# The second product of eight tiles as seven half-size products (one level of Strassen, in Winograd's form)

**Profile.** The page is one execution under the profiler, slowest core; times in us unless marked ns, Lnnn a source line. Parts: engine busy times, 40 slices in busy tenths (PEclk is TensorE's granted clock), DMA queues, the critical chain, the costliest instruction groups (busy, mean ns, idle before and its releaser), DMA issues.

```text
span 1867.2 us, 24544 instructions; the slowest of 8 cores (1861.9 to 1867.2 us)
## 1 busy us (share of the span) xinstructions
PE 1831.5 (98%) x8432; PEld 898.1 (48%) x8528; DVE 837.8 (45%) x1073; ACT 686.6 (37%) x857; POOL 224.5 (12%) x483
## 2 busy tenths in 40 slices
PE   5999999999999999999999999999999999999998
PEld 3554445454454544445444454544545445454453
DVE  6756455474455455376323134435344443223232
ACT  5785014032250523505225053442524425053240
POOL 2000134101213122000000001101011010000000
PEclk9999999999999999999999999999999999999999
DMA  8656455494415245284311215426153260402101
GB/s 260 209 168 229 132 163 162 130 246 123 154 39 165 102 121 161 46 228 139 107 52 46 101 46 138 111 58 169 23 146 103 57 156 8 130 23 80 57 1 45
DMA packets 114769, 216.34 MB, mean 116 GB/s; under 512 B 65733, under 2 KB 65830, under 8 KB 114650
## 3 DMA queue, kind: packets, MB, share of 16 engines
q1 hardware_dynamic: 102554, 171.55, 32.3%
q0 software_dynamic: 12096, 43.22, 7.9%
HBM read 158.12 MB, written 41.94 MB: 107 GB/s over the span
## 4 chain that ended last, share of the span: by engine, by line
PE 96%; issue 2%; DVE 1%; DVEq 1%; ACT 0%; DMA 0%; POOL 0%; POOLq 0%; ACTq 0%
PE K L592 47%; PE K L608 44%; PE K L707 2%; PE K L623 1%; PE K L624 1%; PE K L719 0%; PE K L696 0%; PE K L573 0%; DMA pring<-x 0%; PE K L675 0%; PE K L674 0%; DVEq L1043 0%; DVEq L753 0%; ACT g L1092 0%; DVE preb L848 0%
## 5 line engine op out<-in xcount | busy, mean ns | idle before, releaser
L608 PE MATMUL K<-s2T,g 128*128 128x512 fp8e4 x3904 | 850.0, 379 | 1.9 <-DVE tmp L823 1.9
L592 PE MATMUL K<-xn_a,s1T 128*128 128x512 bf16 x3750 | 839.0, 380 | 7.2 <-DVE xn_a L794 1.2
L1092 ACT ACTIVATE g<-K,b1c_s,alpha 128x512 bf16<-128x512 f32 x512 | 396.0, 774 | 644.6 <-PE K L592 633.1
L592 PEld LDWEIGHTS K<-xn_a,s1T 128*128 128x128 fp8e4 x3840 | 435.0, 113 | 400.7 <-issue 9.2
L608 PEld LDWEIGHTS K<-s2T,g 128*128 128x128 bf16 x3904 | 381.0, 98 | 463.5 <-issue 6.0
L823 DVE SCALAR_TENSOR_TENSOR tmp<-K,alpha 128x512 f32<-128x512 f32 x96 | 66.3, 690 | 307.7 <-PE K L608 307.6
L837 DVE TENSOR_TENSOR preb<-preb,K 128x512 f32<-128x512 f32 x64 | 43.8, 685 | 301.4 <-PE K L624 301.4
L848 DVE SCALAR_TENSOR_TENSOR preb<-preb,rstd,gamma_rep 128x1024 f32<-128x1024 f32 x64 | 82.0, 1281 | 163.7 <-POOL rstd L470 163.7
L1110 ACT ACTIVATE xnb<-xbr,stt 128x1024 bf16<-128x1024 f32 x56 | 67.9, 1235 | 124.4 <-DMA xbr<-x 70.8
L1143 ACT ACTIVATE preb<-zbuf,stt 128x1024 f32<-128x1024 f32 x48 | 59.3, 1235 | 119.2 <-DMA zbuf<-x 115.7
L477 POOL DMA_DIRECT2D out<-zbuf x55 | 31.2, 568 | 518.2 <-DVE zbuf L831 465.5
(11 more groups left out here) (157 smaller groups left out, 728.7 us busy)
## 6 DMA issues: line engine op xcount, KB each, us to landing
pring<-x SPq DMA_DIRECT2D x75, 512.0 KB, 3.8
xbr<-x SPq DMA_DIRECT2D x56, 512.0 KB, 5.3
out<-zbuf POOLq DMA_DIRECT2D x55, 512.0 KB, 3.2
wreg<-opwz SPq DMA_DIRECT2D x64, 384.0 KB, 5.7
zbuf<-x SPq DMA_DIRECT2D x48, 512.0 KB, 4.5
wreg<-w2t SPq DMA_DIRECT2D x32, 512.0 KB, 4.5
wreg<-w1t SPq DMA_DIRECT2D x16, 512.0 KB, 5.2
out<-pring POOLq DMA_DIRECT2D x16, 512.0 KB, 5.8
```

Of the source, the lines that this page charges most:

```text
L592: mm = t_.matmul(bank[:, :], s1v[:, m, :, c], src[:, 512 * c: 512 * (c + 1)], start=(c == 0), stop=(c == 7))
L608: mm = t_.matmul(bank[:, :], gsrc[:, 512 * k + 128 * j: 512 * k + 128 * (j + 1)], s2T[:, D * k + 512 * hf: D * k + 512 * (hf + 1)], start= ...
L1092: s.activation(g_of(t)[:, 512 * m: 512 * (m + 1)], KB[q % 3][:, :], AF.Gelu, bias=b1c[:, m: m + 1], scale=alpha1[:, m: m + 1]).then_inc(ac ...
```

**Old kernel.**

| | us |
|---|---|
| time, median of 3 runs | 1868.89 (1866.37 to 1869.1) |
| time of the profiled execution | 1868.7 |
| span of its slowest core | 1867.2 |
| spans of the eight cores | 1861.9 to 1867.2 |
| PE busy | 1831.5 (98%) |
| DVE busy | 837.8 (45%) |
| ACT busy | 686.6 (37%) |
| POOL busy | 224.5 (12%) |

**Task.**

```python
xn = _layernorm(x, axis=-1)
x = x + _L0_attn_ref(xn, ...) + _L0_ffn_ref(xn, w1, b1, w2, b2)

def _binarize(w):
    alpha = jax.lax.stop_gradient(jnp.mean(jnp.abs(w), axis=1, keepdims=True))
    bw = alpha * jnp.sign(w)
    return w + jax.lax.stop_gradient(bw - w)

def _L0_ffn_ref(x, w1, b1, w2, b2):     # 65,536 rows, D = 1024, H = 4096
    bw1 = _binarize(w1)
    h = jnp.einsum('bsd,hd->bsh', x, bw1) + b1
    h = jax.nn.gelu(h, approximate=False)
    bw2 = _binarize(w2)
    out = jnp.einsum('bsh,dh->bsd', h, bw2) + b2
    return out
```

**Change tried.** In tiles 8 to 15 the second product is seen as a 2x2 block product: rows r and 2+r of the tile's four groups of 128, the hidden values in halves, the output columns in halves. For r = 0 and 1 seven products of 16 matmuls (`win`) take the place of eight, in the order M1, M4, M2, M5, M7, M6, M3. Three sums of signs (T1, T2, T4) go to new fp8 tiles laid over free space, a fourth takes the place of a quarter of s2T; all are made once, by 16 VectorE operations within the first product of tile 8 (`signs_sum`). The four sums of activations are made in place in g0 by VectorE for each r (`win_head`, `win_c11`), 128 x 2048 bf16 elements each. The products are joined by VectorE through two f32 tiles (`vsum`, `asum`). T4 takes the third slot of the ring in `pring`, which so has two; with that, loads, stores and the attention steps of tiles 0 to 3 are put in another order, the last of the four groups of rows into the following tile's first product.

The diff, without the lines that only rename, count or allot semaphores:

```diff
+W0 = 8
+
+W_PE = ("M1", "M4", "M2", "M5", "M7", "M6", "M3")
+W_BANK = ({"P": 3, "R": 4, "X": 7, "Q": 0}, {"P": 1, "R": 2, "X": 3, "Q": 4})
+W_ACC = {"M1": "P", "M2": "P", "M4": "R", "M7": "R", "M5": "X", "M3": "X", "M6": "Q"}
+
...
 XN_AT = {0: 0, 5: 1, 14: 2, 21: 3}
 SQ_AT = {8: 0, 15: 1, 22: 2, 29: 3}
 LIE_AT = {3: 0, 10: 1, 17: 2, 24: 3}
+
+XN_D = {1: -1, 3: 0, 7: 1, 14: 2, 21: 3}
+SQ_D = {3: -1, 8: 0, 15: 1, 22: 2, 29: 3}
+LIE_D = {5: 0, 10: 1, 17: 2, 24: 3}
...
+def groups(t):
+
+    return (0, 1, 2, 3) if t <= W0 else (0, 2, 1, 3)
+
+
+def behind(t):
+    return 9 <= t - 1 < 9 + NDEF
+
+
+def place(t, at_d, at, m):
+
+    k = (at_d if behind(t) else at).get(m)
+    if k is None or t < NDEF:
+        return None
+    return (t - 10, 3) if k < 0 else (t, groups(t)[k])
+
...
+    T1 = over(wreg, "T1", [128, 16 * 512], FP8, 0)
+    T2 = over(wreg, "T2", [128, 16 * 512], FP8, 16384)
+    T4 = [over(acc, "T4a", [128, 8 * 512], FP8, 0), over(pring, "T4b", [128, 8 * 512], FP8, 8192)]
+
+    vsum = over(g1, "vsum", [128, 512], F32, 30720)
+    asum = over(cbz, "asum", [128, 512], F32, 0)
+    assert nc.lookup_mloc(cbT).addr == nc.lookup_mloc(cbz).addr + 1024
+
     KB = [ctx.enter_context(nc.psum_tensor(f"K{i}", [128, 512], F32)) for i in range(8)]
...
     def xslot(t, j):
         if t < NDEF:
-            e = (4 * t + j) % 3
+            e = (4 * t + j) % 2
             return pring[:, D * e: D * (e + 1)]
         return zbuf[:, D * j: D * (j + 1)]
...
-                sy.wait_ge(st_d[e % 3], 16 * (e // 3))
+            if e >= 2:
+                sy.wait_ge(st_d[e % 2], 16 * (e // 2))
             else:
                 sy.wait_ge(dve_acc, NGRP)
             sy.dma_start(out=xslot(d, j),
-                         in_=x_h[512 * d + 128 * j: 512 * d + 128 * (j + 1), :]).then_inc(ld_d[e % 3], 16)
+                         in_=x_h[512 * d + 128 * j: 512 * d + 128 * (j + 1), :]).then_inc(ld_d[e % 2], 16)
...
+                if NDEF - 1 <= t < NTILE - 1 and u in (4, 6):
+                    z_load(t + 1, groups(t + 1)[u // 2 - 2])
+                if 9 <= t < 9 + NDEF and u == 7:
                     def_load(t - 9, 3)
-                if NDEF - 1 <= t < NTILE - 1 and u in (4, 6):
-                    z_load(t + 1, u // 2 - 2)
 
...
             else:
-                g.wait_ge(dve_y, 8 * (t - NDEF) + 2 * j + 2)
+                g.wait_ge(dve_y, 8 * (t - NDEF) + (4, 8, 3, 7)[j])
             g.dma_start(out=out_h[512 * t + 128 * j: 512 * t + 128 * (j + 1), :],
                         in_=ystage(t, j)).then_inc(st[j], 16)
 
...
+                        in_=ystage(t, 1)[:, 512 * hf: 512 * hf + 512]).then_inc(st[1], 16)
+            if hf == 0:
+                store(t, 3)
+        for j in (0, 2, 3):
             g.wait_ge(st[j], 16 * NTILE)
-        g.wait_ge(st[3], 16 * NTILE + 16)
-        for e in range(3):
-            g.wait_ge(st_d[e], 16 * len(range(e, 4 * NDEF, 3)))
+        g.wait_ge(st[1], 16 * NTILE + 16)
+        for e in range(2):
+            g.wait_ge(st_d[e], 16 * len(range(e, 4 * NDEF, 2)))
...
+        def win(t, r, p):
+
+            w = 14 * (t - W0) + 7 * r
+            q = 8 * (t - W0) + 4 * r
+            bank = KB[W_BANK[r][W_ACC[p]]]
+            if p == "M1" and r == 0:
+                if t == W0:
+                    t_.wait_ge(dve_ev, 8 * W0)
+                else:
+                    t_.wait_ge(dve_w, w)
+            if p == "M4" and t == W0 and r == 0:
+                t_.wait_ge(dve_t, 3)
+            if p == "M2":
+                t_.wait_ge(dve_w, w + 1)
+            if p == "M5":
+                t_.wait_ge(dve_s, q + 1)
+                if r == 1:
+                    t_.wait_ge(dve_w, w - 4)
+            if p == "M7":
+                t_.wait_ge(dve_s, q + 2)
+                t_.wait_ge(dve_w, w + 2)
+                if t == W0 and r == 0:
+                    t_.wait_ge(dve_t, 4)
+            if p == "M6":
+                t_.wait_ge(dve_s, q + 3)
+                if r == 1:
+                    t_.wait_ge(dve_w, w - 1)
+            if p == "M3":
+                t_.wait_ge(dve_s, q + 4)
+                t_.wait_ge(dve_w, w + 4)
+            for k in range(16):
+
+                kk = k if p in ("M1", "M6", "M7") else 16 + k
+                row = r if p in ("M1", "M6", "M2", "M3") else 2 + r
+                if r == 0 and p in ("M1", "M4"):
+                    t_.wait_ge(act_gelu, h1_seq(t, kk) + 1)
+                if p in ("M1", "M2"):
+                    mov = s2T[:, D * kk: D * kk + 512]
+                elif p in ("M7", "M3"):
+                    mov = s2T[:, D * kk + 512: D * kk + 1024]
+                elif p == "M4":
+                    mov = T4[k // 8][:, 512 * (k % 8): 512 * (k % 8 + 1)]
+                else:
+                    mov = (T1 if p == "M5" else T2)[:, 512 * k: 512 * (k + 1)]
+                mm = t_.matmul(bank[:, :], g0[:, 512 * kk + 128 * row: 512 * kk + 128 * (row + 1)], mov,
+                               start=(k == 0 and p in ("M1", "M4", "M5", "M6")),
+                               stop=(k == 15), skip_group_check=True)
+            mm.then_inc(pe_w, 1)
 
...
                 if t == 2 and m < 3:
                     t_.wait_ge(dve_ev, 6)
+                if t > W0 and m == 0:
+
+                    t_.wait_ge(dve_w, 14 * (t - W0) - 1)
                 h1(t, m)
-                if t >= NDEF and m in LIE_AT:
-                    lie(t, LIE_AT[m])
+                tj = place(t, LIE_D, LIE_AT, m)
+                if tj:
+                    lie(*tj)
+            if t >= W0:
+                for r in range(2):
+                    for i in range(7):
+                        if 9 <= t < 9 + NDEF and i in (2, 5):
+                            lie(t - 9, 2 * r + i // 4)
+                        win(t, r, W_PE[i])
+                continue
             for u in range(8):
                 if t in MEAN_AT and u == MEAN_AT[t]:
                     mean_rows(t // 4)
                 if t in CHAIN_AT and 0 <= u - CHAIN_AT[t] < 5:
                     chain(t // 4, u - CHAIN_AT[t])
-                if 9 <= t < 9 + NDEF and u % 2 == 1:
-                    lie(t - 9, u // 2)
                 o2_unit(t, u)
 
...
+        g0v = g0[:].rearrange("p (k r c) -> p k r c", r=4, c=128)
+        s2v = s2T[:].rearrange("p (k h c) -> p k h c", h=2, c=512)
+        T1v = T1[:].rearrange("p (k c) -> p k c", c=512)
+        T2v = T2[:].rearrange("p (k c) -> p k c", c=512)
+        T4v = [a[:].rearrange("p (k c) -> p k c", c=512) for a in T4]
+
+        def signs_sum(which, c):
+
+            k = slice(4 * c, 4 * c + 4)
+            kk = slice(16 + 4 * c, 20 + 4 * c)
+            if which == 1:
+                if c == 0:
+                    v.wait_ge(pe_fin, 2)
+                i_ = v.tensor_tensor(T1v[:, k, :], s2v[:, k, 1, :], s2v[:, k, 0, :], ALU.subtract, saturate=False)
+            if which == 2:
+                i_ = v.tensor_tensor(T2v[:, k, :], s2v[:, kk, 1, :], T1v[:, k, :], ALU.subtract, saturate=False)
+            if which == 4:
+                i_ = v.tensor_tensor(T4v[c // 2][:, 4 * (c % 2): 4 * (c % 2) + 4, :], s2v[:, kk, 0, :], T2v[:, k, :],
+                                     ALU.subtract, saturate=False)
+            if which == 3:
+                if c == 0:
+                    v.wait_ge(pe_o2, 8 * W0)
+                i_ = v.tensor_tensor(s2v[:, k, 1, :], s2v[:, kk, 1, :], s2v[:, k, 1, :], ALU.subtract, saturate=False)
+            if c == 3:
+                i_.then_inc(dve_t, 1)
+            v.drain()
+
+        def zpart(j, hf):
+            return zbuf[:, D * j + 512 * hf: D * j + 512 * hf + 512]
+
+        def into_z(j, hf, y):
+
+            s = slice(512 * hf, 512 * hf + 512)
+            v.tensor_tensor(y, y, alpha2[:, s], ALU.mult)
+            v.drain()
+            v.tensor_tensor(zpart(j, hf), zpart(j, hf), y, ALU.add).then_inc(dve_y, 1)
+
+        def win_head(t, r):
+
+            w = 14 * (t - W0) + 7 * r
+            K = [KB[W_BANK[r][c]] for c in "PRXQ"]
+            a11, a21 = g0v[:, 0:16, r, :], g0v[:, 0:16, 2 + r, :]
+            a12, a22 = g0v[:, 16:32, r, :], g0v[:, 16:32, 2 + r, :]
+            v.wait_ge(pe_w, w + 1)
+            v.tensor_copy(vsum[:, :], K[0][:, :]).then_inc(dve_w, 1)
+            v.wait_ge(pe_w, w + 2)
+            v.tensor_copy(asum[:, :], K[1][:, :]).then_inc(dve_w, 1)
+            v.tensor_tensor(a22, a21, a22, ALU.add).then_inc(dve_s, 1)
+            v.drain()
+            v.tensor_tensor(a21, a11, a21, ALU.subtract).then_inc(dve_s, 1)
+            v.drain()
+            v.tensor_tensor(a11, a22, a11, ALU.subtract).then_inc(dve_s, 1)
+            v.drain()
+
+        def win_c11(t, r):
+            w = 14 * (t - W0) + 7 * r
+            y = tmp[:, 512 * r: 512 * (r + 1)]
+            a11, a12 = g0v[:, 0:16, r, :], g0v[:, 16:32, r, :]
+            v.wait_ge(pe_w, w + 3)
+            v.tensor_tensor(a12, a12, a11, ALU.subtract).then_inc(dve_s, 1)
```

(152 more changed lines are left out.)

**Forecast.** TensorE was taken to bound the kernel wherever the change acts. Savings of 20 and 3.5 us, less 8 us in tiles 9 to 12 and 1 us at the end, gave about 15 us saved: 1854 us, between 1836 and 1871.

**After the run.** The kernel now needs 3.2% more time.

The changed kernel takes 1929.55 us against 1868.64 us (medians of four executions each): 1.0325 times as long, 95% interval 1.0305 to 1.0346. The profiled execution took 1928.1 us, its slowest core's span is 1926.6 us.

The account below looks back on a forecast made before the run.

Parts of the forecast that it names:

- TensorE bounds the kernel: Second products, tiles 8 to 15: 32 of 256 matmuls fewer, 7.0 us a tile, 56 us in all if TensorE never waits.
- tiles 13 to 15: Second products without late groups: each VectorE sum is ready before its product, about 20 us saved.
- the longer last join: End of the kernel: VectorE's last join of products takes longer, costing 1 us more.
- the bf16 sums run at twice the pace of f32: VectorE's 2048-wide sums between the products: about 1.2 us each in bf16, instead of 2.3 us.
- tile 8 saves 3.5 us: Tile 8: fp8 sign sums and attention work overfill the first product; second starts some 3.5 us late, 3.5 us saved.
- M2 waits 2 to 3 us in the late tiles: Second products of tiles 9 to 12: TensorE waits 2 to 3 us at M2.
- M6 of r = 1 starts about 5 us late: Tiles 9 to 12: M6 stands behind `lie`; second product about 58 to 59 against 56.8 us, 2 us lost a tile.
- the following first product is not touched: First products following the late second products: the prediction's sum has no term for them.
- waits cost their length and no more: TensorE's waits in tiles 8 to 12: the prediction's sum has no term for slower matmuls after them.
- The way to the other side: Bf16 sums at 2.3 us hold up M6 of r = 0; late tiles lose 6 us each; about 1872 us; no own chance.

**Why the prediction was wrong.**

The main cause of the measured slowdown is that, in tiles 9 to 12, the attention work for the rows of the first four tiles (the late groups) became a chain on which TensorE waits. Those four tiles took 534.65 us, from the second product of tile 9 to that of tile 13; without that work they need 4 x 105.35 = 421.4 us, as tiles 13 and 14 do, and in the kernel before they took 458 us with it. With that work left out the whole kernel takes 1816.66 us, 113 us less than the change as made and about 54 us less than the kernel before. Of the 113 us, 42.9 are TensorE's wait ahead of M6 of the second half (in its order M6 stands behind the fourth late group's rotation, `lie`, which waits for the third group's addition), 24.8 its waits for GELU in the following first products, 10.7 its waits until VectorE has copied M1 out of its bank, about 7 the late groups' own 32 matmuls (0.216 us each), which the kernel before had as well. The rest, 28 us, is TensorE's slower pace: its busy time in the four tiles is 456.2 us, where 421.4 and 7 would do. The granted clock is 0.90 to 0.94 there on average and 1.00 in tiles 13 and 14; in the 4 us that follow a wait of 6.04 us in tile 10 it was 0.50, the lower of its two levels (1.2 of 2.4 GHz).

The forecast was 1854 us, 76 us less than measured. Of these, 23 us come from M6's wait (42.9 us against 4 x 5), 25 from the waits for GELU and 28 from the slower pace; what else was off cancels to within a few us.

- *That TensorE bounds the kernel and an eighth of each second product is saved if it never waits: right.* Where no late group is at work a second product takes 48.35 instead of 55.80 us. From first matmul to first matmul of the next product it was 55.5 us there before, so tiles 13 to 15 save 21 us, where 20 were predicted, and the longer last join costs 2.3 us after the last matmul, where 1 was predicted.
- *That the bf16 sums run at twice the pace of f32, which no row of the kernel before showed: right.* 2048 elements took 1.23 us, those in fp8 2.29 us. The Trainium skill, "VectorE: DVE Perf Modes", section "The perf-mode tier table (the rule you actually need)", gives 1224 ns for a bf16 `tensor_tensor` of 2048 elements and 2293 ns in fp32; this trace agrees at 1225 ns for bf16.
- *That tile 8 saves 3.5 us: too much.* The forecast had the second product start 3.5 us late. It was M2 that waited, 4.5 us for VectorE, and the pace fell after it: its 16 matmuls took 6.06 us in the records against 3.62 for the next 16 (granted clock 0.94 over the second product); the second product took 55.70 us, nothing saved.
- *That M2 waits 2 to 3 us in the late tiles: right,* 10.7 us in four tiles.
- *That M6 of r = 1 starts about 5 us late and a late second product lasts 58 to 59 us: this is the step that failed first.* (The forecast's own terms, seven eighths of 55.8 us, 1.0 us for the late matmuls and 5 and 2 to 3 us of waiting, add up to 57 to 58 us.) The place was right and so was the beginning of the chain: the store and load of the slot took 5.67 and 5.24 us in tile 9, even less than the 6.5 and 6.5 assumed. But the prediction let the third group's addition follow its normalizing at once. It didn't look at what else waits in ScalarE's queue behind that normalizing: the squaring of the second group. VectorE's finish of the second group needs those squares, stood idle 10.65 us for them, and stands ahead of the fourth sum, of the join and of the third group's addition. M6's wait was 12.4 us and the second product 66.79 us. With the squaring moved one place ahead, nothing else, M6 waited 5.8 us a tile on average instead of 10.7 and the kernel took 1909.69 us. With three slots in the ring instead of two and the old order, so that the normalizing finds its data early, it took 1909.57 us: the same wait, taken away from its other end. What stayed of it, in both, was GpSimd's factor for the second group, whose two operations had 5.5 to 7.3 us between them, behind three DMA issues; with that factor moved ahead of the stores as well M6 waited 4.1 us a tile. The Trainium skill, "Perfetto Trace Analysis", section "Tensor Engine Instruction (MATMUL, LD_WEIGHTS)", says that ScalarE, VectorE and GpSimd are strictly first in, first out; this trace agrees: ScalarE stood idle 29.21 us for a load, while a squaring behind it had had its input for 19 us.
- *That the following first product is not touched: wrong by omission.* The fourth late group had been put there, and no term of the sum covers it, though it cost 25 us in waits. The first product of tile 10 took 65.41 us instead of 57.00. Its factor's two GpSimd operations had 5.47 us between them, behind three DMA issues, VectorE's finish came after them, ScalarE's next normalizing after that, and the GELUs behind it. With that factor alone put ahead of two of the stores the kernel took 1917.83 us: the waits for GELU fell from 24.8 to 20.2 us only, as the next factor now had such a gap (5.44 us in tile 10).
- *That waits cost their length and no more: wrong.* After the wait of 12.4 us in tile 9 M6's 16 matmuls took 4.72 us in the records, the 16 behind them 3.62. The sum left out all of the 28 us of slower pace.
- *The way to the other side, bf16 sums at 2.3 us with about 1872 us: not what happened.* The kernel came out slower by queues, not by operations.

With the one squaring and two factors moved and no work taken away, the kernel took 1883.52 us: 46 of the 61 us by which it was slower than the kernel before were the order in the queues and not the amount of work on VectorE, which was busy for 1023.2 us there and 1022.5 us before those moves. With a third slot on top (the kernel then lacks one half of a sum of signs) it took about 1871 us, level with the kernel before. The 55 us from there down to the 1816.66 us without the late groups are, in the two profiles (57.5 us apart), 22.1 us of waits for GELU, 10.7 for the copy of M1, 4.1 ahead of M6, 7 of the late groups' own matmuls and about 14 of slower pace. How much of that further reordering would save, and whether VectorE's load has a part in it, was not tried and stays open.

**What to carry to other kernels.**

When a change shortens or reorders work, follow each wait on the path through *all* engines' programs in their order: an instruction is as late as the latest input of everything ahead of it in its queue, whether it needs that input or not. Here M6's own sums lay ready in tile 9 before TensorE's wait of 12.4 us began. A buffer taken away from a ring is felt first by whoever stands in line behind the one that waits for it, here the squaring of another group. And put work that only needs short, early data (the squaring, the factor) ahead of anything that waits for a transfer, before judging that an engine has too much to do.

**What the runs showed of the hardware that was not expected.**

Two dependent GpSimd operations on 128x1 elements had 0.15 us between them where no DMA had just been issued on GpSimd. Where one had been issued up to 2 us before, they had 2.3 to 2.8 us in tiles 9 and 10 of the kernel before, and 6.3 and 7.6 us in two later tiles; where three had, 5.0 to 8.4 us. With the three issues some 12 us back they had 0.40 us. What makes them wait was not tested by itself.

The same sum of waits cost different times. With the fourth group's factor moved, TensorE's waits from tile 8 on were 83.1 us against 82.9, but its waits for GELU were seven of up to 4.3 us instead of four of up to 6.5, and the matmuls were busy for 8.2 us less on the slowest core. Nor did the length of a wait fix its price: after M2's wait of 2.60 us in tile 9 its 16 matmuls took 3.61 us in the records, after one of 2.96 us in tile 10 they took 6.55 us. With all three steps moved, a wait of 2.98 us for GELU in tile 10 was followed by 8 matmuls in 1.89 us, one of 1.99 us later in the same product by 8 in 2.81 us.
